# Base sums and gate/up bias of a mixture-of-experts layer as TensorE products

### What is the reference?

```python
def cond(x, idx, table):             # a 32x32 matrix per batch element mixes its 32 sequence rows
    return einsum('bct,bcd->bdt', x, table[idx])        # layer 0 adds a bias column

def bit_linear(x, w, b): ...         # rms norm, rounding to 8 bits, sign weights; layer 0 only

def experts(x, g, gb, w1, b1, w2, b2):
    y = gelu(x @ g[e] + gb[e]) * (x @ w1[e] + b1[e])
    return y @ w2[e] + b2[e]         # per expert e

x  = x + bit_linear(gelu(bit_linear(cond(x, idx0, W0), w1, b1)), w2, b2)
y  = cond(x, idx1, W1)
combine = normalised top-2 of sigmoid(y @ wa)            # 16 routed experts
routed  = sum_e combine[e] * experts(y, rg, rgb, rw1, rb1, rw2, rb2)[e]
shared  = sum over 2 shared experts of experts(y, sg, sgb, sw1, sb1, sw2, sb2)
out = x + (y + shared + routed)
```

### What does the change do?

The sums x1 + y + shared bias, 16 operations on GpSimd between the sends of the loop, go away. In their place `rest` makes four products instead of two: (blk1 + identity) times x1, which is y + x1, the two shared down products, and a matrix with ones in row 0 times the summed bias. ScalarE, not VectorE, then copies the finished sum out of PSUM. In `up` the gate/up bias is a third product by the same one-row matrix; ScalarE's gelu and VectorE's gating read PSUM directly. GpSimd builds the one-row matrix and the 8 matrices blk1 + identity before the scatter. The `rest` of tile 0 stands at the same place in TensorE's program as before.

```diff
@@ POOL
+            made(nc.gpsimd.memset(first_row[:, :], 0.0))
+            nc.gpsimd.affine_select(out=first_row[:, :], in_=first_row[:, :], pattern=[[0, P]], compare_op=ALU.not_equal,
+                                    fill=1.0, base=0, channel_multiplier=1).then_inc(p_const, 1)
...
+            pool.wait_ge(t_c0, NT)
+            for g in range(NT):
+                pool.wait_ge(p_blk1, g + 1)
+                nc.gpsimd.tensor_tensor(blk_plus[:, g, :], blk1[:, g, :], ident_f[:, :], ALU.add).then_inc(p_plus, 1)
...
-            def sum_rows(g):
-
-                made(nc.gpsimd.tensor_tensor(base[:, g, :], x1_sb[:, g, :], y_sb[:, g, 0:D], ALU.add))
-
-            def sum_bias(g):
-
-                nc.gpsimd.tensor_tensor(base[:, g, :], base[:, g, :], bshared_sum[:, :], ALU.add).then_inc(p_sum, 1)
-
             for t in range(NS):
                 send(t, t % RING)
-                if t < 2 * NT:
-                    (sum_rows, sum_bias)[t % 2](t // 2)
...
             for n, g in enumerate(POOL_SUMS):
-                pool.wait_ge(v_base, g + 1)
+                pool.wait_ge(a_base, g + 1)
                 pool.wait_ge(a_scaled, n + 1)
@@ ACT
             def gate(t, b, first):
-                act.wait_ge(v_gub, t + 1)
+                act.wait_ge(t_gu, t + 1)
                 if not first:
                     act.wait_ge(v_yr, t - 1)
-                nc.scalar.activation(gl[:, b, :], gub[:, b, 0:F], ACT.Gelu).then_inc(a_gl, 1)
+                nc.scalar.activation(gl[:, b, :], M[0][:, b * 512:b * 512 + F], ACT.Gelu).then_inc(a_gl, 1)
...
+            for g in range(NT):
+                act.wait_ge(t_base, g + 1)
+                nc.scalar.activation(base[:, g, :], T[g % 2][:, 0:D], ACT.Copy).then_inc(a_base, 1)
 
             act.wait_ge(v_prob, 1)
             for g in POOL_SUMS:
@@ DVE
-            def rest(g):
-                dve.wait_ge(t_base, g + 1)
-                dve.wait_ge(p_sum, g + 1)
-                nc.vector.tensor_tensor(base[:, g, :], base[:, g, :], T[g % 2][:, 0:D], ALU.add).then_inc(v_base, 1)
...
-            def biased(t, b, e, first):
-                dve.wait_ge(t_gu, t + 1)
-                if not first:
-                    dve.wait_ge(a_gl, t - 1)
-                nc.vector.tensor_tensor(gub[:, b, :], M[0][:, b * 512:b * 512 + 2 * F],
-                                        brow[:, bass.ds(e, 1), :].rearrange("p a n -> p (a n)"), ALU.add).then_inc(v_gub, 1)
 
             def gated(t, b, first):
                 dve.wait_ge(a_gl, t + 1)
                 if not first:
                     dve.wait_ge(t_yr, t - 1)
-                nc.vector.tensor_tensor(yr[:, b, :], gub[:, b, F:2 * F], gl[:, b, :], ALU.mult).then_inc(v_yr, 1)
+                nc.vector.tensor_tensor(yr[:, b, :], M[0][:, b * 512 + F:b * 512 + 2 * F], gl[:, b, :], ALU.mult).then_inc(v_yr, 1)
...
-            for g in range(EARLY, NT):
-                rest(g)
-                if g >= LAG_SUM and g - LAG_SUM not in POOL_SUMS:
-                    combine(g - LAG_SUM)
-            for g in range(NT - LAG_SUM, NT):
+            for g in range(NT):
                 if g not in POOL_SUMS:
                     combine(g)
@@ PE
             def rest(g):
 
                 pe.wait_ge(v_shy, SH * (g // HALF + 1))
+                pe.wait_ge(p_plus, g + 1)
+                pe.wait_ge(p_bsum, 1)
                 if g >= 2:
-                    pe.wait_ge(v_base, g - 1)
+                    pe.wait_ge(a_base, g - 1)
+                mm(T[g % 2][:, 0:D], blk_plus[:, g, :], x1_sb[:, g, :], True, False)
                 for e in range(SH):
-                    last = mm(T[g % 2][:, 0:D], shy[:, e, g * P:(g + 1) * P], wsh[:, e, DO:DO + D], e == 0, e == SH - 1)
-                last.then_inc(t_base, 1)
+                    mm(T[g % 2][:, 0:D], shy[:, e, g * P:(g + 1) * P], wsh[:, e, DO:DO + D], False, False)
+                mm(T[g % 2][:, 0:D], first_row[:, :], bshared_sum[:, :], False, True).then_inc(t_base, 1)
...
             def up(t, b, e, first):
                 pe.wait_ge(a_xrT, t + 1)
                 if not first:
-                    pe.wait_ge(v_gub, t - 1)
+                    pe.wait_ge(v_yr, t - 1)
+                gu = M[0][:, b * 512:b * 512 + 2 * F]
+                mm(gu, first_row[:, :], brow[:, bass.ds(e, 1), :].rearrange("p a n -> p (a n)"), True, False)
                 for k in range(KD):
-                    last = mm(M[0][:, b * 512:b * 512 + 2 * F], xrT[:, b, k, :],
-                              wres[:, bass.ds(e, 1), gate_at(k):gate_at(k) + 2 * F].rearrange("p a n -> p (a n)"), k == 0, k == KD - 1)
+                    last = mm(gu, xrT[:, b, k, :], wres[:, bass.ds(e, 1), gate_at(k):gate_at(k) + 2 * F].rearrange("p a n -> p (a n)"),
+                              False, k == KD - 1)
                 last.then_inc(t_gu, 1)
```

More of the change, by code:

```diff
@@ L23 @@
 REST_FROM = NS + 1
-LAG_SUM = 6
 POOL_SUMS = (0, 3, 5)
-EARLY = 0
 RING = 4
@@ L97, in adaln_moe @@
         ident_f = sb("ident_f", [P, P])
+        first_row = sb("first_row", [P, P])
         ident_b = sb("ident_b", [P, P], bf16)
@@ L159, in adaln_moe @@
         shy = sb("shy", [P, SH, NT * P])
+        blk_plus = blk0
         base = x1_sb
@@ L163, in adaln_moe @@
         xrT = sb("xrT", [P, 2, KD, P])
-        gub = sb("gub", [P, 2, 2 * F])
         gl = sb("gl", [P, 2, F])
@@ L189, in adaln_moe @@
         d_pick = sems("d_pick", NT)
-        p_const, p_pow, p_blk1, p_xb, p_own, p_sum, p_rq0 = group("p_const p_pow p_blk1 p_xb p_own p_sum p_rq0")
+        p_const, p_pow, p_blk1, p_xb, p_own, p_plus, p_bsum, p_rq0 = group("p_const p_pow p_blk1 p_xb p_own p_plus p_bsum p_rq0")
         v_own, v_empty, v_row, v_blk0, v_mean, v_h0, v_max0, v_var, v_scale = group(
@@ L194, in adaln_moe @@
             "v_turned v_pre v_max1 v_x1 v_chosen v_second v_prob v_count v_slot v_window v_tex")
-        v_shy, v_base, v_rr, v_dest, v_gub, v_yr = group("v_shy v_base v_rr v_dest v_gub v_yr")
+        v_shy, v_rr, v_dest, v_yr = group("v_shy v_rr v_dest v_yr")
         v_res = sems("v_res", NT)
-        a_sign, a_sq0, a_gelu, a_sq1, a_rq1, a_y, a_aff, a_shg, a_gl, a_yrT, a_xrT, a_abs, a_scaled, a_taken = group(
-            "a_sign a_sq0 a_gelu a_sq1 a_rq1 a_y a_aff a_shg a_gl a_yrT a_xrT a_abs a_scaled a_taken")
+        a_sign, a_sq0, a_gelu, a_sq1, a_rq1, a_y, a_aff, a_shg, a_gl, a_yrT, a_xrT, a_abs, a_base, a_scaled, a_taken = group(
+            "a_sign a_sq0 a_gelu a_sq1 a_rq1 a_y a_aff a_shg a_gl a_yrT a_xrT a_abs a_base a_scaled a_taken")
         t_mean, t_c0, t_turn, t_mm1, t_mm2, t_c1, t_logit, t_rank, t_tot = group(
@@ L201, in adaln_moe @@
         t_sh, t_base, t_xr, t_gu, t_yr, t_dn = group("t_sh t_base t_xr t_gu t_yr t_dn")
-        P_ALL = 13
+        P_ALL = 14
         HALF = NT // 2
@@ L380, in send @@
                                              rr[:, s, :], None).then_inc(d_rr[s], 16)
-            def sum_rows(g):
-                made(nc.gpsimd.tensor_tensor(base[:, g, :], x1_sb[:, g, :], y_sb[:, g, 0:D], ALU.add))
-            def sum_bias(g):
-                nc.gpsimd.tensor_tensor(base[:, g, :], base[:, g, :], bshared_sum[:, :], ALU.add).then_inc(p_sum, 1)
             pool.wait_ge(d_bd, 16)
-            made(nc.gpsimd.tensor_tensor(bshared_sum[:, :], bdown_sb[:, E, :], bdown_sb[:, E + 1, :], ALU.add))
+            nc.gpsimd.tensor_tensor(bshared_sum[:, :], bdown_sb[:, E, :], bdown_sb[:, E + 1, :], ALU.add).then_inc(p_bsum, 1)
             for t in range(NS):
                 send(t, t % RING)
-                if t < 2 * NT:
-                    (sum_rows, sum_bias)[t % 2](t // 2)
             for n, g in enumerate(POOL_SUMS):
-                pool.wait_ge(v_base, g + 1)
+                pool.wait_ge(a_base, g + 1)
                 pool.wait_ge(a_scaled, n + 1)
@@ L704, in _ @@
             shared(3)
-            def rest(g):
-                dve.wait_ge(t_base, g + 1)
-                dve.wait_ge(p_sum, g + 1)
-                nc.vector.tensor_tensor(base[:, g, :], base[:, g, :], T[g % 2][:, 0:D], ALU.add).then_inc(v_base, 1)
-            for g in range(EARLY):
-                rest(g)
             def experts(t, n):
@@ L747, in rows @@
                                         ALU.add).then_inc(v_rr, 1)
-            dve.wait_ge(d_brow, 16)
             dve.wait_ge(d_bd, 16)
@@ L760, in _ @@
                     gated(t, t % 2, t < 2)
-                if 0 <= (t := i) < NS:
-                    biased(t, t % 2, ex[t], t < 2)
                 if 0 <= (t := i - 3) < NS:
@@ L766, in combine @@
             def combine(g):
-                dve.wait_ge(v_base, g + 1)
+                dve.wait_ge(a_base, g + 1)
                 dve.wait_ge(d_pick[g], 16)
@@ L962, in _ @@
                 pe.wait_ge(d_we[e], 16)
+            pe.wait_ge(d_brow, 16)
             turn_rows(0, 0, 0, 0, True)
@@ L980, in _ @@
                 if i >= REST_FROM:
-                    rest(EARLY + i - REST_FROM)
-            for g in range(EARLY + NS + 3 - REST_FROM, NT):
```

(2 more changed lines are left out.)

### Where does the old version spend its time?

The page is one execution under the profiler, slowest core; times in us unless marked ns, Lnnn a source line. Parts: engine busy times, 40 slices in busy tenths (PEclk is TensorE's granted clock), DMA queues, the critical chain, the costliest instruction groups (busy, mean ns, idle before and its releaser), DMA issues.

```text
span 176.2 us, 2821 instructions
## 1 busy us (share of the span) xinstructions
PE 126.2 (72%) x630; PEld 89.6 (51%) x631; DVE 130.2 (74%) x368; ACT 78.5 (45%) x183; POOL 98.2 (56%) x136
## 2 busy tenths in 40 slices
PE   0017049475459897998999599999999999998000
PEld 0014035122258786874443488777677788776000
DVE  1216347999997976987797489999999979844590
ACT  0058238999897457123111364343334445400320
POOL 1377065698693100277774007888888856570460
PEclk9999656999755999996999999999999999999855
DMA  1936902999034672999831543444434554224971
GB/s 49 356 124 216 333 8 70 323 197 386 14 113 126 224 252 91 293 397 428 342 127 62 153 107 96 155 125 140 160 120 121 182 167 133 77 105 153 296 249 45
DMA packets 17710, 31.36 MB, mean 178 GB/s; under 512 B 2752, under 2 KB 12224, under 8 KB 17440
## 3 DMA queue, kind: packets, MB, share of 16 engines
q1 hardware_dynamic: 13728, 23.57, 41.9%
q0 software_dynamic: 2768, 6.45, 10.2%
q10 hardware_dynamic: 1200, 1.18, 2.1%
HBM read 21.84 MB, written 9.34 MB: 177 GB/s over the span
## 4 chain that ended last, share of the span: by engine, by line
DVE 23%; issue 18%; PE 15%; POOL 14%; DMA 14%; ACT 10%; SPq 2%; DVEq 2%; POOLq 0%
PE S L784 6%; POOL token_out L379 6%; PE M L784 5%; POOL slot_in L372 4%; ACT arena L441 4%; DMA cond<-table,rowidx 4%; PE T L792 4%; DVE owner L724 3%; DVE x_sb L746 3%; DMA arena<-token_out 3%; DVE gub L732 3%; POOL cond L306 3%; DMA idx_sb<-idx 3%; DVE yr L739 2%; DMA slot_in<-y_sb,slot 1%
## 5 line engine op out<-in xcount | busy, mean ns | idle before, releaser
L379 POOL DMA_INDIRECT token_out<-x_sb,dest x31 | 30.3, 977 | 21.8 <-DVE dest L726 14.3
L784 PE MATMUL M<-arena,xrT 128*128 x124 | 33.4, 391 | 0.0
L372 POOL DMA_INDIRECT slot_in<-y_sb,slot x16 | 15.6, 976 | 20.4 <-DVE slot L624 15.8
L784 PEld LDWEIGHTS M<-arena,xrT 128*128 128x128 f32 x124 | 21.1, 190 | 3.8 <-issue 1.8
L784 PE MATMUL S<-x_sb,blk 128*128 128x256 f32 x32 | 12.5, 511 | 12.7 <-DVE blk L535 12.6
L482 ACT ACTIVATE gl<-gub 128x128 f32<-128x128 f32 x31 | 9.6, 310 | 24.0 <-DVE gub L732 24.0
L784 PE MATMUL S<-arena,yrT 128*128 x62 | 19.7, 400 | 0.0
L784 PE MATMUL M<-yT_sb,wsh 128*128 128x512 f32 x32 | 15.9, 655 | 0.0
L746 DVE TENSOR_TENSOR x_sb<-S,bdown_sb 128x256 f32<-128x256 f32 x31 | 12.8, 414 | 2.3 <-PE S L784 1.4
L732 DVE TENSOR_TENSOR gub<-M,raw 128x256 f32<-128x256 f32 x31 | 12.9, 416 | 2.1 <-PE M L784 1.4
L792 PE MATMUL T<-ident_f,arena 128*128 128x128 f32 x64 | 11.5, 334 | 4.0 <-ACT arena L448 3.9
(11 more groups left out here) (140 smaller groups left out, 279.2 us busy)
## 6 DMA issues: line engine op xcount, KB each, us to landing
arena<-wrouted SPq DMA_DIRECT2D x16, 384.0 KB, 3.6
xr<-slot_in SPq DMA_DIRECT2D x31, 129.0 KB, 2.2
bdown_sb<-bdown SPq DMA_DIRECT2D x1, 2304.0 KB, 13.2
slot_in<-empty SPq DMA_DIRECT2D x1, 2064.0 KB, 11.5
raw<-brouted SPq DMA_DIRECT2D x1, 2048.0 KB, 15.6
arena<-token_out SPq DMA_DIRECT2D x8, 256.0 KB, 4.9
x_sb<-x ACTq DMA_DIRECT2D x2, 512.0 KB, 8.7
raw<-w1t SPq DMA_DIRECT2D x1, 1024.0 KB, 9.4
```

Of the source, the lines that this page charges most:

```text
L372: nc.gpsimd.indirect_dma_start(slot_in, bass.IndirectOffsetOnAxis(ap=slot[:, g, k:k + 1], axis=0), y_sb[:, g, :], None).then_inc(d_scatter ...
L379: nc.gpsimd.indirect_dma_start(token_out, bass.IndirectOffsetOnAxis(ap=dest[:, t:t + 1], axis=0), rr[:, s, :], None).then_inc(d_rr[s], 16)
L784: return nc.tensor.matmul(o, l, r, start=start, stop=stop)
```

### How long did it take before?

| | us |
|---|---|
| median of 3 runs | 179.06 (179.02 to 180.65) |
| the profiled execution: span (its own time is not given apart from it) | 176.2 |
| first gate/up product of the loop starts | 99.58 |
| last down product of the loop starts | 155.47 |
| last send on GpSimd starts | 157.70 |
| fetch of `picked` begins | 160.24 |
| last base product ends | 162.51 |
| last weighted sum ends | 171.55 |
| busy in the span: TensorE, VectorE, ScalarE, GpSimd | 126.2, 130.2, 78.5, 98.2 |

### What did the forecast say?

The prediction took packed TensorE to bound the loop at 2.06 us a step, with a longer end of four-product sums, scalings and GpSimd's additions making the last store 12 us later: 179.1 + 12 = 191 us, range 187.5 to 194.5.

### Did it help?

Slower: a run takes 8.5% more time than it did.

The changed kernel takes 194.56 us (median of 4 runs, 193.68 to 195.66); the kernel before, in as many runs beside it, 179.86 us (179.02 to 181.22). The ratio is 1.085, 95% interval 1.080 to 1.091: slower by 14.7 us. The forecast was 191.0 us, in a range to 194.5; the measured time lies just above the range. Some runs of every kernel fall in a slower state; the ratios compare the other runs alone, while medians and ranges are over all runs.

What follows compares the result with a forecast made beforehand.

Steps and rivals of the forecast that it cites:

- a step of 2.06 us: TensorE in the routed-tile loop: the third product adds 0.43 us to the packed 1.63 us step.
- a loop 9 to 9.5 us longer: Loop over 31 routed tiles: the last down product starts 9 to 9.5 us later, near 165.
- base products until 177 us: After the last down product: `rest` takes four products; six tiles take 10.4 us instead of 5.4, ending near 177.
- ScalarE's scalings behind its eight copies: ScalarE at the end: all eight base copies precede the scalings for GpSimd, which start near 177.6 instead of 171.
- GpSimd's last sum at 183 us: Kernel end: after the first tile's 0.9 us of scalings, GpSimd adds three tiles at 1.5 us each, to 183.
- The work ahead of the scatter lies in GpSimd's idle time.: GpSimd before the scatter: the new work falls in idle time; no term for it in the sum.
- 179.1 us: Starting time of the forecast's sum, to which 12 us was added.
- 13.3 + 0.9 - 4.5: Loop: 31 x 0.43 added, `rest(0)` growing from 0.87 to 1.73, less about 4.5 lost before in some 14 steps at 1.92.
- carried as 12: Kernel end: last sum at 183 against 171.55 before, so the last store goes out 12 us later.
- the scalings of the kernel before: ScalarE at the end: the scalings for GpSimd start near 177.6 instead of 171.

### Why the forecast of 191 us was right on the loss and 3.6 us too low

**The main cause is the third gate/up product.** The loop over 31 tiles was filled by TensorE at 1.63 us a step wherever VectorE did not hold it at about 1.92. The change put a float32 product of 0.43 us into each step, and the step is 2.06 us from the fourth tile nearly to the last. Leaving out this one product took the changed kernel from 194.6 to 182.8 us and its loop from 66.0 to 53.3 us (the kernel before: 179.9 and 56.1 us); adding it alone to the kernel before took that to 189.4 us. The forecast said that: a step of 2.06 us, a loop 9 to 9.5 us longer. It is 9.9 us longer. It follows from the starts of the matmuls, with no gap between them; a busy share of 72% for the whole kernel would have said the opposite.

**The relief of VectorE and GpSimd was real and worth nothing.** With the base products alone the step fell to 1.63 us in nearly the whole loop, which was 3.6 us shorter than before. Under the third product TensorE is the limit of all steps, and VectorE stands idle 31.8 us ahead of one operation. So the parts do not add: 8.9 us for the one and 1.95 us for the other would give 191.4 us.

**The end came as forecast, with one term missing.** The forecast had base products until 177 us, ScalarE's scalings behind its eight copies and GpSimd's last sum at 183 us, 18 us behind the last down product; measured 18.6 us (16.1 before). Missing was that two stores now leave after GpSimd's last sum, where one left after VectorE's: stores are issued in a fixed order, with tile 7 behind tile 5. From the last sum to the end of the span it is 5.5 us in all five kernels with the base products, 4.2 to 4.7 in the three without. That is 0.8 us. That the second store makes it is read from the program's order and was not isolated.

**The step that failed: "The work ahead of the scatter lies in GpSimd's idle time."** The forecast put this work at nothing. GpSimd does wait 15.8 us ahead of the first scatter; but the new instructions do not all lie in that wait, and what lies there disturbs another engine. In the profiled changed kernel this cost 2.0 us.

- The one-row matrix is built right ahead of a power operation that the chain waits for. It delays that by 0.73 us: 13.1 us from the preceding power operation, in all six kernels that have it there, against 12.4 before and in the kernel in which it is built near 15 us. It also pushes the statistics on VectorE that follow into the time in which GpSimd masks eight matrices: in the kernel with the added work alone the last two of them took 0.36 and 0.44 us where they took 0.16 and 0.22. From that power operation to the next it is 0.1 to 0.55 us longer in all six kernels than in the two without the delay (13.48 us in both).
- The eight additions blk1 + identity do lie in a wait of GpSimd, but just then VectorE works on 128x4 statistics that the chain needs. Some of these take 0.36 to 0.49 us in place of 0.16 to 0.22, 0.95 us together; this shows in each of the five kernels with the additions there, and in none of the three without. The Trainium skill has a rule that fits: its page "SBUF — State Buffer", section "Who interferes with whom", has VectorE and GpSimd share a port pair that one of them holds for its whole instruction. By that rule an operation on VectorE with two inputs in SBUF is held up by a GpSimd instruction that reads SBUF, and the trace agrees for both of them (0.16 to 0.41 and 0.16 to 0.37 us); two of three operations with a scalar grow as well, the third (0.17 us) and the reciprocal (0.18 us) do not. That it is the port, and not something else that the two engines share, no run here isolates.
- Together these make 1.8 to 2.2 us in the five kernels that have both pieces (2.0 in the profiled changed kernel, of the 3.7 us by which its loop starts later after the first power operation). Added alone to the kernel before, the work made it slower by 4.3 us (ratio 1.024, 1.016 to 1.032), of which the profiled execution has 1.9 us ahead of anything that was added; moved out of the way in the changed kernel, it brought 192.8 us.
- The other 1.7 us of the changed kernel lie behind the first scatter, 1.5 of them between the last scatter's start and the loop (7.80 us against 6.33 before). The changed kernel run again took 6.63 us there, so 1.2 us of it comes and goes between executions of one kernel. In two of the other kernels with both pieces another 1.4 us lies ahead of the first scatter, where their granted clock was between 0.52 and 0.79 for some microseconds and that of the other three 1.00. Why the clock fell in those two, and whether the added work makes that more likely, stays open.

The forecast was 3.6 us too low: 0.8 us because it started from 179.1 us where the kernel before took 179.9 in this comparison, and 2.7 us in the loss. The 2.0 us ahead of the loop and the 0.8 us of stores fill that, as far as the spread of the runs lets one say. The kernel in which the GpSimd work is moved was 12.3 us slower than before, with the 0.8 us of stores in it.

The forecast had slips that did not decide it. Its terms for the loop, 13.3 + 0.9 - 4.5, give 9.7 us and not 9 to 9.5; the 4.5 is itself 14 x 0.29 = 4.1, where the kernel with the base products alone shows 4.4 (3.56 + 0.87). From 171.55 to 183 us it is 11.5 us and was carried as 12. And the scalings of the kernel before ran from 162.92 us on and not from 171, on which no term hangs. That these partly cancel is luck.

### What carries over to other kernels?

On these runs, moving an addition to TensorE is free only where TensorE's starts show gaps; count what a product costs by the distance between starts in a dense stretch, times the number of steps, and compare the step with the next engine's before crediting any relief. An engine's idle time is not a free place by itself: look at what directly follows in its program on the critical chain, at which small operations of the neighbour engine run in the same microseconds, and at which of them a delay would push into such a place. When an engine becomes last at the end, follow the order in which the stores are issued behind it.

### What did the runs show of the hardware?

- VectorE operations on only 128x4 elements took 0.36 to 0.49 us beside GpSimd additions of 128x128, against 0.16 to 0.22 us without: more than twice, although they move next to no data. Beside GpSimd's masking of 128x128 matrices they took up to 0.44 us, and there one that had stayed at 0.17 us beside the additions took 0.33 us in the kernel without the bias product: which of them grow depends on the moment.
- The granted clock did not fall at the same places in each kernel: between 80 and 93 us it was at half for up to 5 us in some (0.50 from 82.5 to 87.5 us in the changed kernel), in the one with GpSimd's work moved it was 1.00 there and fell at the loop's start instead, where its first steps took longer. Whether the shift of the work ahead moved it was not isolated.
- Two float32 products cost 0.87 us back to back and the third 0.43 us: weight loads of 0.19 us for each entry stayed hidden behind the 0.22 us of the entry before, also for a weight tile that is the same in each step.
